# First batch's queries projected straight into the scores' layout, first loads in another order, first layer norm on VectorE

## What was changed

The first batch's queries no longer go through DRAM. The query weights are copied four times into `wq4` (a region that is free until the feed-forward weights come), so that a projection of one group of two head pairs gives the channels repeated in all four quarters of the partitions. ScalarE writes the result for even and odd heads with a 0/1 column (`emask`) as scale, and VectorE replaces the upper 64 partitions by the low part. The bias is loaded by pairs of heads, with the keys' spreading and the x loads between them; the second batch's context is loaded among the first loads; the last two x pairs are loaded in the first and second rounds of the loop over the batches. The first layer norm runs on VectorE but for its power, and the statistics of the second move from head 3 to head 8. The first keys are projected ahead of the bias row.

```diff
+        wq4 = region_ffw[:, 0:KC * NP * P].rearrange("p (k a n) -> p k a n", k=KC, a=NP)
+        wq4_copies = region_ffw[:, 0:KC * NP * P].rearrange("p (m g c a) -> p m g c a", m=2 * KC, g=GH, c=4)
...
-            def load_bias(g):
-                window = bass.AP(rel_row, g * GH * NREL, [[1, TQ], [NREL, GH], [1, TK]])
+            def load_bias(p):
+                window = bass.AP(rel_row, 2 * p * NREL, [[1, TQ], [NREL, 2], [1, TK]])
...
-            sp.dma_start(x_sb[:, 0:2, :], x[:, 0:2, :]).then_inc(x_loaded[0], 16)
+            load_x(0)
             sp.dma_start(wq_sb, ...)
             sp.dma_start(wv_sb, ...)
+            load_ctx(1)
...
             load_bias(0)
             spread_k(0, 0)
-            store_q(0)
+            load_bias(1)
             store_k(0, 1)
-            spread_q(0)
+            load_bias(2)
+            load_x(1)
+            load_bias(3)
             spread_k(0, 1)
-            load_ctx(1)
-            for g in range(1, NG):
-                load_bias(g)
-            for c in range(1, B // 2):
-                sp.dma_start(x_sb[:, 2 * c:2 * c + 2, :], x[:, 2 * c:2 * c + 2, :]).then_inc(x_loaded[c], 16)
+            for p in range(4, NP):
+                load_bias(p)
             sp.dma_start(wo_sb[:], woT.rearrange("(c p) m -> p c m", p=P)).then_inc(loaded["wo"], 16)
             for b in range(1, B):
...
                 spread_k(b, 0)
+                if b < B // 2 - 1:
+                    load_x(b + 1)
                 store_k(b, 1)
...
+            def project_first_q(m, bk):
+                pe.wait_ge(k_low, m + 1)
+                for g in range(GH):
+                    for k in range(KC):
+                        mm = nc.tensor.matmul(bk[:, g * TQ:(g + 1) * TQ], wq4[:, k, GH * m + g, :], xT[:, k, 0:TQ],
+                                              start=(k == 0), stop=(k == KC - 1))
+                mm.then_inc(q0_made, 1)
...
-            for m in range(KC):
-                for k in range(KC):
-                    project_k(0, m, k, bank[3 + m])
-            turn_x(0, bank[1])
-            pe.wait_ge(loaded["wq"], 16)
-            project_q(0, bank[0])
+            for k in range(KC):
+                project_k(0, 1, k, bank[4])
+            pe.wait_ge(loaded["ident"], 16)
+            turn_x(0, bank[1])
+            pe.wait_ge(wq4_done, 4)
+            pe.wait_ge(xT_done, 1)
+            for m in range(KC):
+                project_first_q(m, bank[3 + m])
...
+            def repeat_wq(copy):          # two copies on ScalarE, two on VectorE
+                act.wait_ge(loaded["wq"], 16)
+                nc.scalar.copy(wq4_copies[:, :, :, copy, :],
+                               wq_sb.rearrange("p c (m a g) -> p (c m) g a", m=KC, g=GH)).then_inc(wq4_done, 1)
+            def first_queries_high(m, e):
+                act.wait_ge(q0_made, m + 1)
+                act.wait_ge(loaded["emask"], 16)
+                nc.scalar.activation(qm[:, 0, e, m::KC, :], bank[3 + m][:, 0:GH * TQ]..., ACT.Copy,
+                                     scale=emask_sb[:, e:e + 1]).then_inc(q0_high, 1)
...
+            def first_queries_low(m, e):
+                dve.wait_ge(q0_high, 2 * (m + 1))
+                high = qm[64:, 0, e, m::KC, :]
+                nc.vector.scalar_tensor_tensor(out=high, in0=bank[3 + m][64:, 0:GH * TQ]...,
+                                               scalar=emask_sb[64:, e:e + 1], in1=high.bitcast(F32),
+                                               op0=ALU.mult, op1=ALU.subtract).then_inc(q0_low, 1)
...
-            variance((0, 1), ln_var)
+            for b in range(2):
+                ins = nc.vector.bn_stats(stats[:, b, :], x_sb[:, b, :])
...
+            dve.wait_ge(ln_rstd, 1)
+            for b in range(2):
+                ins = nc.vector.tensor_scalar(xn[:, b, :], x_sb[:, b, :], mv[:, b, 0:1], rstd[:, b:b + 1], ALU.subtract, ALU.mult)
+            ins.then_inc(xn_done, 1)
...
-                    if h == 3:
+                    if h == (8 if b == 0 else 3):
                         dve.wait_ge(x_loaded[c], 16)
                         variance((2 * c, 2 * c + 1), ln_var)
```

More of the change, by code:

```diff
@@ L62, in bucket_of, with build @@
     return bucket + (NBUCKET // 2 if rel > 0 else 0)
-def build(nc, x, ctxT, mask, wqT, wkT, wvT, woT, relT, w_gate, w_up, w_down, onehot, ident, out):
+def build(nc, x, ctxT, mask, wqT, wkT, wvT, woT, relT, w_gate, w_up, w_down, onehot, ident, emask, out):
     rel_row = nc.dram_tensor("rel_row", [H, NREL], F32, kind="Internal")
@@ L115, in build @@
         wq_sb, wk_sb, wv_sb = (region_w[:, m * KC * DM:(m + 1) * KC * DM].rearrange("p (c n) -> p c n", c=KC) for m in range(3))
+        wq4 = region_ffw[:, 0:KC * NP * P].rearrange("p (k a n) -> p k a n", k=KC, a=NP)
+        wq4_copies = region_ffw[:, 0:KC * NP * P].rearrange("p (m g c a) -> p m g c a", m=2 * KC, g=GH, c=4)
         rel_sb = sb("rel_sb", [NBUCKET, H])
+        emask_sb = sb("emask_sb", [P, 2])
         nmax = sb("nmax", [TQ, PSLOTS])
@@ L150, in build @@
         x_loaded = [sem(f"x_loaded{c}") for c in range(B // 2)]
-        loaded = {n: sem(f"loaded_{n}") for n in ("wq", "wk", "wv", "wo", "ident", "rel", "mask")}
+        loaded = {n: sem(f"loaded_{n}") for n in ("wq", "wk", "wv", "wo", "ident", "rel", "mask", "emask")}
         ffw_loaded = [sem(f"ffw_loaded{m}") for m in range(3)]
         ctx_loaded = [sem(f"ctx_loaded{b}") for b in range(B)]
-        bias_loaded = [sem(f"bias_loaded{g}") for g in range(NG)]
+        bias_loaded = [sem(f"bias_loaded{p}") for p in range(NP)]
         qm_loaded = [sem(f"qm_loaded{u}") for u in range(2)]
@@ L163, in build @@
         q_made, q_high, q_low = sem("q_made"), sem("q_high"), sem("q_low")
+        wq4_done, q0_made, q0_high, q0_low = sem("wq4_done"), sem("q0_made"), sem("q0_high"), sem("q0_low")
         k_made, k_high, k_low = sem("k_made"), sem("k_high"), sem("k_low")
@@ L211, in group, with q_loads @@
             return r // (2 * FC), r // FC % 2, r % FC
+        def q_loads(b):
+            return b // 2 + b % 2
         def scaled(n):
@@ L230, in load_ctx, with load_x @@
                 sp.dma_start(craw[:, b % 2], ctxT[:, b]).then_inc(ctx_loaded[b], 16)
-            def load_bias(g):
-                window = bass.AP(rel_row, g * GH * NREL, [[1, TQ], [NREL, GH], [1, TK]])
-                sp.dma_start(bias_sb[:, g * GH:(g + 1) * GH, :], window).then_inc(bias_loaded[g], 16)
+            def load_bias(p):
+                window = bass.AP(rel_row, 2 * p * NREL, [[1, TQ], [NREL, 2], [1, TK]])
+                sp.dma_start(bias_sb[:, 2 * p:2 * p + 2, :], window).then_inc(bias_loaded[p], 16)
+            def load_x(c):
+                sp.dma_start(x_sb[:, 2 * c:2 * c + 2, :], x[:, 2 * c:2 * c + 2, :]).then_inc(x_loaded[c], 16)
             def store_q(b):
[L238 to L241, removed]
+                sp.wait_ge(q_high, b)
+                sp.wait_ge(q_low, b)
+                if b >= 2:
+                    sp.wait_ge(qm_loaded[(b + 1) % 2], 16 * 8 * q_loads(b - 1))
                 sp.dma_start(q_rows.ap().rearrange("s p n -> p s n"), qnat[:, b % 2].bitcast(F32)).then_inc(q_stored, 16)
@@ L245, in spread_q @@
                 u = b % 2
-                sp.wait_ge(q_stored, 16 * (b + 1))
+                sp.wait_ge(q_stored, 16 * b)
                 if b >= 2:
@@ L338, in add_mask @@
                 b, p = k // (H // 2), k % (H // 2)
-                if b == 0 and p % 2 == 0:
-                    pool.wait_ge(bias_loaded[p // 2], 16)
+                if b == 0:
+                    pool.wait_ge(bias_loaded[p], 16)
                 if p == 0:
@@ L366, in scale_weights @@
                                         ALU.mult).then_inc(ffw_done, 1)
-            link(nc.gpsimd.memset(unit[:], 1.0))
-            nc.gpsimd.tensor_tensor(unit[:], unit[:], unit[:], ALU.pow)
             nc.gpsimd.memset(mhalf[:], -0.5).then_inc(fill_done, 1)
@@ L373, in _ @@
             nc.gpsimd.memset(knat[:, :, :, TK:].bitcast(F32), 0.0).then_inc(fill_done, 1)
-            normalize(slice(0, 2), ln_var, ln_rstd, 1, xn_done)
+            link(nc.gpsimd.memset(unit[:], 1.0))
+            nc.gpsimd.tensor_tensor(unit[:], unit[:], unit[:], ALU.pow)
+            pool.wait_ge(fill_done, FILLS)
+            pool.wait_ge(ln_var, 1)
+            nc.gpsimd.tensor_tensor(rstd[:, 0:2], veps[:, 0:2], mhalf[:, 0:2], ALU.pow).then_inc(ln_rstd, 1)
             for k in range(NH // 2):
@@ L386, in _ @@
                     normalize(slice(b - 2, b - 1), ln2_var, ln2_rstd, b - 1, xn2_done)
-                if p == 5 and b + 1 < B // 2:
+                if p == (6 if b == 0 else 5) and b + 1 < B // 2:
                     normalize(slice(2 * b + 2, 2 * b + 4), ln_var, ln_rstd, b + 2, xn_done)
@@ L433, in scores @@
                 b, h = n // H, n % H
-                if h == 0:
-                    pe.wait_ge(qm_loaded[b % 2], 16 * 8 * (b // 2 + 1))
+                if h == 0 and b >= 1:
+                    pe.wait_ge(qm_loaded[b % 2], 16 * 8 * q_loads(b))
```

(90 more changed lines are left out.)

## What the kernel has to compute

```python
# x: (8, 100, 256), ctx: (8, 361, 256), 16 heads, d_k = 16
y = layernorm(x)
q, k, v = (y @ Wq.T), (ctx @ Wk.T), (ctx @ Wv.T)        # split into 16 heads each
scores = einsum('bqhd,bkhd->bhqk', q, k) + rel_bias[:, bucket(k_pos - q_pos)]
scores = where(mask, scores, -1e9)
x = x + einsum('bhqk,bkhd->bqhd', softmax(scores), v).reshape(B, T_q, 256) @ Wo.T
x = x + ffn(layernorm(x))      # gate, up, down: weights to 4 bits by blocks of 32,
                               # activations to 16 bits by the largest value of the whole tensor
```

## Where the time went without the edit

| | before |
|---|---|
| median of 3 runs | 296.61 us (295.76 to 297.55) |
| the profiled execution's own time | 293.91 us |
| its span in the profile | 291.9 us |
| TensorE busy | 216.2 us (74%) |
| VectorE busy | 194.9 us (67%) |
| ScalarE busy | 168.1 us (58%) |
| GpSimd busy | 138.9 us (48%) |
| granted TensorE clock, mean | 0.903 |
| chain that ended last, DMA x_sb<-in_x | 4% |
| chain that ended last, DMA q_rows<-region_k | 2% |

### One profiled run, no edit

The page is one execution under the profiler, slowest core; times in us unless marked ns, Lnnn a source line. Parts: engine busy times, 40 slices in busy tenths (PEclk is TensorE's granted clock), DMA queues, the critical chain, the costliest instruction groups (busy, mean ns, idle before and its releaser), DMA issues.

```text
span 291.9 us, 5678 instructions
## 1 busy us (share of the span) xinstructions
PE 216.2 (74%) x1857; PEld 178.0 (61%) x1857; DVE 194.9 (67%) x544; ACT 168.1 (58%) x458; POOL 138.9 (48%) x144
## 2 busy tenths in 40 slices
PE   1851909999899799799998898888859993000992
PEld 0440707777777677577776776666659993000991
DVE  4200216659687689587789577775675599998934
ACT  1220406779579577578788487785535499293110
POOL 0440078569969887777997696862200000000000
PEclk9985675999999999999999999999959999555898
DMA  6485874685665694667677546300000000000003
GB/s 190 125 232 131 233 245 142 169 250 148 163 174 125 163 276 119 165 173 188 159 244 173 133 126 164 102 3 2 0 2 0 0 2 2 0 0 0 0 0 112
DMA packets 18146, 33.84 MB, mean 116 GB/s; under 512 B 2386, under 2 KB 12866, under 8 KB 18118
## 3 DMA queue, kind: packets, MB, share of 16 engines
q1 hardware_dynamic: 17768, 33.08, 41.5%
q10 hardware_dynamic: 350, 0.42, 0.5%
HBM read 25.07 MB, written 8.42 MB: 115 GB/s over the span
## 4 chain that ended last, share of the span: by engine, by line
PE 52%; DVE 14%; issue 12%; DMA 9%; ACT 7%; SPq 3%; POOL 1%; ACTq 0%; DVEq 0%; POOLq 0%
PE bank L459 13%; PE bank L440 6%; PE bank L428 6%; PE bank L421 6%; PE bank L631 5%; PE bank L624 5%; PE bank L477 4%; DMA x_sb<-in_x 4%; ACT region_z L701 3%; PE bank L496 2%; DMA q_rows<-region_k 2%; DVE part L1031 2%; PE bank L415 2%; DVE stats L822 2%; DVE region_z L1021 2%
## 5 line engine op out<-in xcount | busy, mean ns | idle before, releaser
L345 POOL TENSOR_TENSOR region_z<-region_bias,mask_add 100x722 f32<-100x722 f32 x64 | 95.8, 1514 | 39.5 <-DMA region_bias<-rel_row 19.7
L701 ACT ACTIVATE region_z<-region_z,nmax 100x361 f32<-100x361 f32 x128 | 76.2, 598 | 27.4 <-DVE nmax L843 26.9
L843 DVE CUSTOM_DVE_ANT_0 region_z<-bank,region_z 100x361 f32<-100x361 f32 x128 | 64.7, 522 | 15.9 <-PE bank L440 15.9
L459 PEld LDWEIGHTS bank<-ident_sb,region_z 100*121 100x121 f32 x384 | 56.5, 190 | 24.5 <-issue 15.6
L440 PE MATMUL bank<-region_k,region_q 128*100 128x362 f32 x128 | 51.6, 406 | 26.5 <-DMA region_q<-q_rows 9.6
L459 PE MATMUL bank<-ident_sb,region_z 100*121 100x100 f32 x384 | 65.8, 282 | 5.1 <-ACT region_z L701 2.6
L852 DVE COPY region_v<-bank 121x300 f32<-121x300 f32 x64 | 30.0, 469 | 29.0 <-PE bank L459 28.9
L440 PEld LDWEIGHTS bank<-region_k,region_q 128*100 128x100 f32 x128 | 22.4, 176 | 30.2 <-issue 18.4
L709 ACT COPY region_v<-bank 121x300 f32<-121x300 f32 x64 | 25.8, 403 | 25.5 <-PE bank L459 23.1
L631 PE MATMUL bank<-region_q,region_k 128*128 128x400 f32 x48 | 11.6, 379 | 26.0 <-DVE region_q L1066 26.0
L421 PE MATMUL bank<-region_c,region_w 128*128 128x361 f32 x64 | 28.2, 536 | 0.0
(11 more groups left out here) (104 smaller groups left out, 310.7 us busy)
## 6 DMA issues: line engine op xcount, KB each, us to landing
region_k<-k_rows SPq DMA_DIRECT2D x32, 362.0 KB, 4.8
k_rows<-region_k SPq DMA_DIRECT2D x16, 362.0 KB, 5.1
region_q<-q_rows SPq DMA_DIRECT2D x64, 50.0 KB, 2.0
region_c<-in_ctxT SPq DMA_DIRECT2D x8, 363.0 KB, 6.3
region_bias<-rel_row SPq DMA_DIRECT2D x4, 564.1 KB
q_rows<-region_k SPq DMA_DIRECT2D x8, 200.0 KB, 3.2
x_sb<-in_x SPq DMA_DIRECT2D x4, 200.0 KB
out_y<-x_sb SPq DMA_DIRECT2D x4, 200.0 KB
```

Source lines behind the costliest of these rows:

```text
L345: nc.gpsimd.tensor_tensor(mbias[:, k % 4], bias_sb[:, 2 * p:2 * p + 2, :], mask_add[:, b:b + 1, :].to_broadcast([TQ, 2, TK]), ALU.add).the ...
L459: mm = nc.tensor.transpose(bk[0:KT, t * TQ:(t + 1) * TQ], prob[:, n % PSLOTS, t * KT:(t + 1) * KT], ident_sb[0:TQ, 0:TQ])
L701: nc.scalar.activation(prob[:, n % PSLOTS, 0:TK], prob[:, n % PSLOTS, 0:TK], ACT.Exp, bias=nmax[:, n % PSLOTS:n % PSLOTS + 1], scale=-1.0, ...
L843: nc.vector.tensor_tensor_reduce(out=prob[:, n % PSLOTS, 0:TK], in0=bank[S_BANKS[n % 3]][0:TQ, 0:TK], in1=mbias[:, n // 2 % 4, n % 2, :], ...
```

## A guess before measuring

The prediction took transfers to bound the first batch: 5.3 us for 1.0 MB less ahead of the second batch's query store plus 2 us for the thin queue, 296.6 - 7.3 = 289.3 us, range 285.0 to 293.0 us.

## On the chip

The kernel now needs 3.3% less time.

The changed kernel takes 287.06 us (median of 4 runs, 286.70 to 292.60) where the kernel before took 297.08 us (median of 4 runs, 295.76 to 301.63). Some executions of every kernel here take some per cent longer at a lower granted clock, and the ratios leave those out. The ratio is 0.9673, with a 95% interval of 0.9622 to 0.9724: 3.3% faster, 9.7 us of the 296.61 us measured first. The forecast of 289.3 us (285.0 to 293.0) was 2.2 us too high. The two profiled executions took 293.91 and 286.75 us, so the two traces show 7.2 us of difference; the profiled run of before was quicker than the four others.

A forecast was written before the change was run, and what follows sets the result against it.

The forecast's parts named there:

- What bounds the kernel there: First batch: bound by transfers, not an engine; the end follows the second batch's start, 7.3 us earlier.
- 14 us less 7.3 us: First batch gains 14 us in all; second batch starts 7.3 us earlier, the rest becomes a wait there.
- The queue ahead of the second batch: Ahead of its query store: 1.0 MB less at 189 GB/s, 5.3 us, plus 2 us; first scores near 49.8 us.
- the thin stretch: Transfer queue ahead of the second batch's query store: stood thin waiting for queries, estimated at 2 us more.
- The terms: Ahead of the second batch: 600 KB of queries and 400 KB of x, 5.3 us, and the thin queue, 2 us.
- The first scores: First batch: set by the first keys' spread, issued by about 17 us; near 21 to 22 us, 6 us earlier.
- The wait for x: First batch, VectorE's 8.0 us wait for the next x pair: removed by later statistics and earlier x load.
- The strongest other side: First batch: longer engine chain delays first scores, second batch's loads stay late, 1.5 us added: 298.1 us; chance of slower 0.03.

The follow-up runs named there:

- the new order of loads alone: Kernel before with bias by pairs, second context early, last two x pairs later, second statistics at head 8; queries still through DRAM: 296.78 us beside 295.83 us of before.
- the direct queries alone: Changed kernel with the old order of loads and statistics at head 3, direct first queries and layer norm on VectorE kept: ratio 0.9868 to the kernel before.

## Review

### Why the prediction was right, and where it was wrong

The main cause of the 9.7 us is that SyncE no longer stands on the first queries' round trip while little is left in the one transfer queue (90 GB/s from 22.5 to 26.5 us in the kernel before, 206 GB/s over the stretch around it), so that the second batch's data come through earlier. With only those waits put back into the changed kernel (a wait for a store and eight tiny transfers, 4 KB in all) the ratio to the kernel before went from 0.9673 to 0.9925, 7.5 of the 9.7 us (5 to 10 us by the two intervals); the queue moved 1 GB/s from 22 to 26 us (252 in the changed kernel), the second batch's query store got through at 47.37 instead of 37.27 us, and its first head ran at 57.31 instead of 47.47 us. By the Trainium skill (DMA: Bandwidth & Descriptors, Anatomy of one DMA) "DMA engines do not wait on semaphores": a wait is served by the issuing sequencer before dispatch. The trace agrees: while SyncE stood and then issued the tiny transfers, up to 26.0 us, the loads behind its wait were not in the queue, which moved 1 GB/s.

- **What bounds the kernel there: right.** The prediction had transfers, not an engine, bound the first batch, and had the end follow the second batch's start and not the first batch's own gain. In both kernels the second batch's first scores ran 0.09 us after their keys had landed (57.05 and 57.14 us before, 46.61 and 46.70 us in the changed kernel). Head 4 of the first batch ran 14.9 us earlier (28.51 against 43.44 us), the second batch 10.2 us, and that lead then was 9 to 10 us up to batch 4. The rest of the first batch's gain became a wait of TensorE of 6.1 us ahead of the second batch; 14 us less 7.3 us, 6.7 us, were forecast. With the new order of loads alone head 4 ran 10.0 us earlier and the third batch 0.2 us: a gain inside the first batch was given back whole.
- **The queue ahead of the second batch: the bytes right, what stands beside them too small.** The sum was 5.3 us for 1.0 MB of bytes less and an estimated 2 us for the thin stretch. The bytes hold: 400 KB of x put back cost 2.5 us in the queue (3.0 us of the whole by the ratios, 0.5 to 5.4 us by their intervals), 600 KB of other data in the queries' place cost 3.1 us, 5.6 us together. The query store got through 9.4 us earlier (46.68 to 37.27 us), which leaves 3.8 us beside the bytes where 2 were put. The sum left out one load: the second batch's context (363 KB), issued at 27.21 us before, is issued at 3.08 us in the changed kernel. By 12 us the changed kernel had moved 2.24 MB and the kernel before 1.81 MB; from there to the store's arrival the kernel before moved 7.16 MB at 206 GB/s, the changed one 5.85 MB at 231 GB/s, 1.3 MB less and not 1.0. At 231 GB/s the 363 KB are 1.6 us, an estimate, and that would leave the thin stretch near its 2 us. No run moved this load alone, so how the 3.8 us divide stays open. The second batch's first scores came at 46.70 us instead of the forecast 49.8 us, 3.1 us of error, of which 2.2 us are left in the whole time.
- **The terms don't add.** The prediction treated them as independent. The new order alone gave nothing measurable (296.78 beside 295.83 us), the direct queries alone 3.9 us (0.9868), both together 9.7 us. SyncE has two waits in a row there, for the queries' store and for the second keys' store. Direct queries remove the first; only the new order puts bias pairs and x into the queue ahead of the second. With the direct queries and the old order SyncE issued nothing from 16.0 to 23.7 us and the queue fell to 128 GB/s; with the new order and the old queries it issued nothing from 17.6 to 21.5 us and only the eight small spreads up to 25.0 us. Either one left over leaves the queue thin. The other way round, 3.1 us of bytes and 10.1 us of waits put back one at a time exceed the 8.6 us by which the kernel with both of them (the new order alone) stood behind: bytes in the queue cover a part of a wait.
- **The first scores: 1 us off, for another reason.** They were forecast at 21 to 22 us with the keys' spreading as the last thing awaited. They ran at 22.79 us. The keys had landed at 20.0 us (issued at 14.8, 5.2 us to landing). TensorE waited for nothing then: it came from the repeated projection of the queries, 6.33 us for its 16 matmuls, and from the value projections that stand between that and the scores in its program.
- **The wait for x: right that it goes, and more than it looks.** The 8.0 us are gone. Taken away by themselves they gain nothing that was measured: with the new order alone 2.1 us of that wait were left. But they had to go for the whole gain. In the kernel before TensorE stood only 0.3 us for the second batch, so the first batch's heads, late by the wait for x, were done just when the data came. With the direct queries and the old order the wait for x was 10.8 us, up to 40.1 us, and TensorE then came without a gap to the second batch's first scores at 54.20 us, 0.45 us after their keys had landed: data that came earlier still would have gained 0.45 us at most there.
- **The strongest other side** (the longer chain on the engines delays the first scores and leaves the second batch as late as before) did not come about, but it was no idle fear: with the first scores held by 8.1 us the second batch started 5.7 us later, so 2.4 us were absorbed. That hold stopped SyncE too, from 26.3 to 34.2 us, so that it does not tell the engines' delay from SyncE's.
- **Not settled.** The traces differ by 7.2 us and the ratio says 9.7. In the traces the lead was 9.3 us at batch 4, 7.3 us at batch 5 and 8.0 us at batch 7, and 1.0 us more went behind the last head. In batch 4 of the changed kernel's execution TensorE stood 2.7 us for its scores, and then the granted clock was 0.5 from 112.6 to 116.0 us, where the kernel before kept 1.00; whether other executions lose the same is not shown. The first layer norm on VectorE was not tried by itself; its output was ready at 13.4 us against 13.2 us, so nothing in the traces gives it a part.

### What to carry to other kernels

On a queue that one engine feeds in program order, look for each wait of that engine and ask what stands behind it and whether the queue holds enough to last through it: the cost of a round trip is less its bytes (here 3.1 us in the queue) than the loads that are not issued meanwhile (here 7.5 us of the whole). Put independent loads ahead of each wait, and expect a part of the gain or none while a second such wait is left (here 3.9 of 9.7 us with one change, nothing measurable with the other). Size a gain in the first stage by when the next stage's data arrive, not by the first stage's own start, and see that the first stage is then done in time to use them.

### What was not expected of the hardware

- Issued late and all together, the same transfers ran slower. In the two kernels in which SyncE issued little until 25 to 26 us, the 2048-byte packets of x then took about 155 ns in the mean and the 1444-byte ones of the bias 86 to 95 ns in the first 5 us, and the bias's 141 to 145 ns in the next 5 us. The changed kernel had 86 and 65 ns in 23 to 28 us, and 87 ns for the bias's in the next 5 us. The rate was 159 and 161 GB/s instead of 244, with a transfer share about as high (0.83, 0.85 and 0.88). Which of the transfers in flight slow each other was not tried.
- The first matmuls ran at the lower clock, though the profile shows none. In the changed kernel's timeline the same 128x361 projection of keys, first and in the second batch, and then in the kernel before, where the granted clock was 0.50:

```profile
5.45 2.77 PE L445 MATMUL bank<-region_c,region_w 128*128 128x361 f32 x4 [5.45 <-DMA region_w<-in_wkT]
...
27.53 0.77 PE L445 MATMUL bank<-region_c,region_w 128*128 128x361 f32 x2
```

```profile
46.70 1.41 PE L421 MATMUL bank<-region_c,region_w 128*128 128x361 f32 x2
```

Two records took 1.39 us first, 0.77 us at full clock and 1.41 us at half. The windows print 1.00 for the start, but the changed kernel's first clock record is at 20.4 us and that of the kernel before at 13.5 us: ahead of it nothing was recorded. By the Trainium skill (TensorE: Matmul & The Clock Gate, Part 1: The HAM clock gate) a cold TensorE runs at 1.2 GHz, half of 2.4 GHz. The durations agree with that, 1.39 against 0.77 us. The repeated projections ran almost wholly in that stretch, from 15.06 to 21.39 us, and they and not the keys were ahead of the first scores.
